# One pass over w7 per batch tile instead of one per pair of batch tiles

## The edit

Each batch tile now goes through all of w7 alone: a visit is (load of w7, batch tile), 60 visits for each of the four tiles, 240 in all, each with its own load of w7. `cross` is 128 columns wide. Only two groups (`AHEAD = 2`) are pooled before the first visit and six inside the visits; h of tiles 1 to 3 and their first factors arrive during the visits before them. Second factors are loaded once a visit in one transfer (two rows per partition of 128 values) instead of twice per round of 256. The label chunks of tiles 0, 1 and 2 are placed between w7 tiles, one about every 30 tiles, from 18 tiles after the end of batch tile 0. The copies of h are written to DRAM from ScalarE's queue instead of SyncE's. Some small buffers share memory.

```diff
+ROWS = HD + REP * DG
 assert MR * DG == TP and ROUNDS * DG * 2 == E
-HB = B // 2
-TILES = ROUNDS * TR - 1
+HALVES = 2 * ROUNDS
+VISITS = [(u, t, t + 1) for t in range(BT) for u in range(HALVES)]
 TH = TR // 2
 RAWS = 4
 CR = 8
+WIDE = P
+def visit_tiles(u):
+    return TH - (u == HALVES - 1)
+TILES = [(v, k) for v, (u, _, _) in enumerate(VISITS) for k in range(visit_tiles(u))]
+ENDS = np.cumsum([visit_tiles(u) for u, _, _ in VISITS]).tolist()
+BEGUN = np.concatenate([[0], np.cumsum([VISITS[v][2] - VISITS[v][1] for v, _ in TILES])])
+FIRST_VISIT = [min(v for v, (_, lo, hi) in enumerate(VISITS) if lo <= t < hi) for t in range(BT)]
+DONE = [max(x for x, (v, _) in enumerate(TILES) if VISITS[v][1] <= t < VISITS[v][2]) for t in range(BT)]
+def later(x, n):
+    return int(np.searchsorted(BEGUN, BEGUN[min(x, len(TILES))] + n))
...
+AHEAD = 2
+VECTOR, TENSOR = {}, {}
+def place_attention():
+    def vector(x, *step):
+        VECTOR.setdefault(x, []).append(step)
+    def tensor(x, *step):
+        TENSOR.setdefault(x, []).append(step)
+    def weighed(x, j, b):
+        vector(x, "weights", j, b)
+        tensor(later(x, 4), "sum", j, b)
+    def divided(x, j):
+        vector(x, "rden", j, 0)
+        tensor(later(x, 8), "transpose", j, 0)
+        if j % 2:
+            tensor(later(x, 16), "h", j // 2, 0)
+    x = 0
+    for j in range(AHEAD, GROUPS):
+        for b in range(NB):
+            size = 9
+            for n in range(GN):
+                vector(x + n * size // GN, "score", j, b * GN + n)
+            x += size
+            if j == AHEAD:
+                continue
+            if b == 0:
+                vector(x - 1, "max", j - 1, 0)
+            if b == 1:
+                weighed(x - 1, j - 1, 0)
+            if b in (2, 3):
+                weighed(x - 2, j - 1, 2 * b - 3)
+                weighed(x - 1, j - 1, 2 * b - 2)
+            if b == 4:
+                divided(x - 1, j - 1)
+    j = GROUPS - 1
+    vector(later(x, 4), "max", j, 0)
+    for b in range(NB):
+        weighed(later(x, 10 + 6 * b), j, b)
+    divided(later(x, 50), j)
+place_attention()
+H_AT = {t: min(x for x, steps in TENSOR.items() if ("h", t, 0) in steps) for t in range(1, BT)}
...
+def place_labels():
+    x = 0
+    for c in range(CHUNKS):
+        t = c // LC
+        x = later(x, 30) if c % LC else max(later(DONE[t], 18), later(x, 30))
+        if t == BT - 1 or later(x, 8) >= len(TILES):
             return
-        before = half + g - 1
-        if (b, pos) == (0, 10):
-            yield "max", before, 0
-        at = {(1, 10): 0, (2, 10): 1, (2, 11): 2, (3, 10): 3, (3, 11): 4}
-        if (b, pos) in at:
-            yield "weights", before, at[b, pos]
-        if (b, pos) == (4, 11):
-            yield "rden", before, 0
-    elif g == half:
-        before = GROUPS - 1
-        if y == 4:
-            yield "max", before, 0
-        if y in (8, 11, 14, 17, 20):
-            yield "weights", before, (y - 8) // 3
-        if y == 28:
-            yield "rden", before, 0
-def tensor_at(x):
-    for step, j, b in attention_at(x - 2):
-        if step == "weights":
-            yield "sum", j, b
-    for step, j, b in attention_at(x - 5):
-        if step == "rden":
-            yield "transpose", j, 0
-    for step, j, b in attention_at(x - 10):
-        if step == "rden" and j % 2:
-            yield "h", j // 2, 0
-LAB0, LABD = 20, 8
-TOWER = {124: (0, 0), 136: (0, 1), 204: (0, 2), 214: (0, 3), 224: (0, 4), 234: (0, 5), 286: (1, 0), 298: (1, 1)}
+        LABELS_AT[x] = c
+place_labels()
+LABEL_X = {c: x for x, c in LABELS_AT.items()}
+CHAIN, TOWER = {}, {}
+for t in range(BT - 1):
+    CHAIN[later(DONE[t], 4)] = (t, 0)
+    CHAIN[later(DONE[t], 9)] = (t, 1)
+for t in range(BT):
+    for half, steps in enumerate(((0, 1), (2, 3, 4, 5))):
+        c = LC * t + LC // 2 * (half + 1) - 1
+        if c in LABEL_X:
+            for n, step in enumerate(steps):
+                x = later(LABEL_X[c], 24 + 12 * n)
+                if t == 0:
+                    x = max(x, later(DONE[1], 60 + 24 * half + 12 * n))
+                if x < len(TILES):
+                    TOWER[x] = (t, step)
...
-        first = sb("first", [P, 2, TR, HB])
-        flat0, flat1 = (first[:, n, :, :].rearrange("p t n -> p (t n)") for n in range(2))
-        second = sb("second", [P, 2, 4, HB])
-        cross = sb("cross", [P, CR, HB])
+        first = sb("first", [P, BT, TR, P])
+        flat0, flat1 = (first[:, 2 * n:2 * n + 2, :, :].rearrange("p t k n -> p (t k n)") for n in range(2))
+        second = sb("second", [P, RAWS, 2, WIDE])
+        cross = sb("cross", [P, CR, WIDE])
...
-            def w7_half(w):
-                if w >= RAWS:
-                    sp.wait_ge(s_cf, tiles_through(w - RAWS))
-                r, s = divmod(w % (2 * ROUNDS), 2)
-                sp.dma_start(raw[:, w % RAWS, :], a["w7"][r, s]).then_inc(s_raw[w % RAWS], 16)
-            for w in range(RAWS):
-                w7_half(w)
-            def copies(ap):
-                return ap.unsqueeze(1).broadcast_to([ap.shape[0], DG, ap.shape[1]])
+            def w7_load(v):
+                if v >= RAWS:
+                    sp.wait_ge(s_cf, ENDS[v - RAWS])
+                r, s = divmod(VISITS[v][0], 2)
+                sp.dma_start(raw[:, v % RAWS, :], a["w7"][r, s]).then_inc(s_raw[v % RAWS], 16)
+            def second_load(v):
+                u, lo, hi = VISITS[v]
+                r, s = divmod(u, 2)
+                if v >= RAWS:
+                    sp.wait_ge(s_cr, ENDS[v - RAWS])
+                for t in range(lo, hi):
+                    if v == FIRST_VISIT[t]:
+                        sp.wait_ge(s_hp[t], 16 * HWRITES)
+                        sp.wait_ge(s_hc[t], 16 * HWRITES)
+                row, again = DG * (r + 1) + TP * s, HD + DG * DG * (r + 1) + TP * s
+                src = bass.AP(h_rows.tensor, row * B + lo * P, [[B, P], [(again - row) * B, 2], [1, (hi - lo) * P]])
+                sp.dma_start(second[:, v % RAWS, :, 0:(hi - lo) * P], src).then_inc(s_se[v % RAWS], 16)
+            for v in range(RAWS):
+                w7_load(v)
...
-            def round_loads(n):
-                more = n + 2 < 2 * ROUNDS
-                if more:
-                    w7_half(2 * n + 4)
-                    if n + 2 not in (ROUNDS, ROUNDS + 1):
-                        sp.wait_ge(s_cr, tiles_of_rounds(n + 1))
-                        second_plain(n + 2)
-                        second_copies(n + 2)
-                    w7_half(2 * n + 5)
-            for n in range(ROUNDS):
-                round_loads(n)
-                if n == 20:
-                    h_out(2)
-                if n == 25:
-                    h_out(3)
+            sp.wait_ge(s_hp[0], 16 * HWRITES)
+            first_plain(0, 0, 0, 0, DG)
+            second_load(0)
+            first_loads(0)
+            for v in range(1, RAWS):
+                second_load(v)
+            sent = 0
+            for v in range(RAWS, len(VISITS)):
+                second_load(v)
+                w7_load(v)
+                now, earlier = ENDS[v - RAWS], ENDS[v - RAWS - 1] if v > RAWS else 0
+                for t in range(1, BT):
+                    if earlier < later(H_AT[t], 8) <= now:
+                        h_out(t)
+                    if earlier < later(H_AT[t], 12) <= now:
+                        sp.wait_ge(s_hp[t], 16 * HWRITES)
+                        sp.wait_ge(s_hc[t], 16 * HWRITES)
+                        first_plain(t, 0, 0, 0, DG)
+                        first_loads(t)
+                if earlier < later(H_AT[BT - 1], 16) <= now:
                     sp.wait_ge(s_ws, NB * GROUPS)
                     sp.wait_ge(s_hx, BT)
-                if 25 < n < 29:
-                    for c in range(2 * (n - 26), 2 * (n - 25)):
-                        label_load(c)
-            sp.wait_ge(s_cr, TILES)
-            factors(1)
-            sp.dma_start(wt1, a["wt1"][0:K, :].rearrange("(c p) n -> p c n", p=KZ)).then_inc(s_top, 16)
-            sp.dma_start(wt1c, a["wt1"][K:K + CTX, :]).then_inc(s_top, 16)
-            sp.dma_start(ctxT, a["ctxT"]).then_inc(s_top, 16)
-            sp.dma_start(wt2, a["wt2"].rearrange("(c p) n -> p c n", p=P)).then_inc(s_top, 16)
-            sp.dma_start(wt3[:, :], a["wt3"]).then_inc(s_top, 16)
-            sp.dma_start(bt1[:, :], a["bt1"]).then_inc(s_top, 16)
-            sp.dma_start(bt2[:, :], a["bt2"]).then_inc(s_top, 16)
-            label_load(6)
-            label_load(7)
-            sent = SBUFS
-            for n in range(ROUNDS, 2 * ROUNDS):
-                round_loads(n)
-                done = TR * (n - ROUNDS + 1)
-                while sent < HALF and LAB0 + LABD * (sent - SBUFS + 1) + 4 <= done:
+                if now >= later(H_AT[BT - 1], 16) and sent < SBUFS:
+                    label_load(sent)
+                    sent += 1
+                if earlier < later(DONE[1], 1) <= now:
+                    sp.wait_ge(s_cr, DONE[1] + 1)
```

(269 more changed lines are left out.)

91 lines of the change are left out of this document (26 added, 65 removed).

## What the kernel has to compute

```python
mask = jnp.sign(jnp.sum(jnp.abs(x), axis=2))[..., None]
q1 = _attn_pool(x, mask, w1, b1, w2)      # exp score, softmax over 50, weighted sum
q2 = _attn_pool(x, mask, w3, b3, w4)
h = jnp.concatenate([q1, q2], axis=1) @ w5 + b5          # 512 x 300
f6 = h @ w6 + b6
iu, ju = jnp.triu_indices(E, k=1)
g = (v @ v.T)[iu, ju]
cross = h[:, iu] * h[:, ju] * g                          # 512 x 44850
f7 = cross @ w7 + b7                                     # w7: 44850 x 300, 54 MB
out8 = jnp.concatenate([f6, f7], axis=1) @ w8 + b8
return jnp.einsum('bu,bku->bk', out8, label_embedding)   # labels: 512 x 200 x 300, 123 MB
...
# then a three-layer tower over the 200 results and 16 context values: 216 -> 512 -> 256 -> 1
```

## Where the time went without the edit

| what | before |
|---|---|
| time, median of 3 runs | 1151.01 us (1148.67 to 1151.56) |
| profiled execution | 1147.82 us, span 1146.0 us |
| busy: TensorE, VectorE, GpSimd, ScalarE | 935.9, 774.0, 422.8, 261.1 us |
| chain that ended last: TensorE, GpSimd, DMA | 71%, 13%, 9% of the span |
| moved by DMA | 307.01 MB, mean 268 GB/s |
| VectorE, four cross tiles of 256 columns back to back | 1.66 us |
| TensorE, ten records of weighted sums (one batch of five rows) | 2.54 us |

### One profiled run, no edit

The page is one execution under the profiler, slowest core; times in us unless marked ns, Lnnn a source line. Parts: engine busy times, 40 slices in busy tenths (PEclk is TensorE's granted clock), DMA queues, the critical chain, the costliest instruction groups (busy, mean ns, idle before and its releaser), DMA issues.

```text
span 1146.0 us, 12573 instructions
## 1 busy us (share of the span) xinstructions
PE 935.9 (82%) x3730; PEld 698.8 (61%) x3730; DVE 774.0 (68%) x2720; ACT 261.1 (23%) x1029; POOL 422.8 (37%) x467
## 2 busy tenths in 40 slices
PE   1557565999999999999996999999999999941212
PEld 0235444777777777777774777777777777731211
DVE  4878625787586666434442698877998886489764
ACT  2554423031050140000000211030113020056543
POOL 7777777302614100000000533320623320089774
PEclk9777797999999999999997999999999999965555
DMA  8644549765665544444699579999998985999993
GB/s 256 207 119 118 144 125 285 250 214 197 202 235 184 182 163 166 136 144 167 235 389 362 218 294 383 381 387 365 367 388 354 379 326 175 389 426 428 426 427 127
DMA packets 81978, 307.01 MB, mean 268 GB/s; under 512 B 9455, under 2 KB 48901, under 8 KB 71670
## 3 DMA queue, kind: packets, MB, share of 16 engines
q1 hardware_dynamic: 72310, 275.48, 63.8%
q0 software_dynamic: 9600, 30.73, 9.5%
HBM read 303.20 MB, written 2.98 MB: 267 GB/s over the span
## 4 chain that ended last, share of the span: by engine, by line
PE 71%; POOL 13%; DMA 9%; DVE 3%; issue 3%; ACT 1%; SPq 0%; POOLq 0%; DVEq 0%; ACTq 0%
PE acc L935 62%; POOL stream L504 8%; PE xp L891 6%; DMA stream<-in_lab 6%; POOL stream L516 3%; DMA first<-h_plain 2%; DVE cross L610 1%; PE xp L912 1%; DVE junk L550 1%; DVE stream L670 1%; DMA stream<-in_pair,idx 1%; PE xp L994 0%; POOL raw L516 0%; PE acc L952 0%; PE xp L984 0%
## 5 line engine op out<-in xcount | busy, mean ns | idle before, releaser
L935 PE MATMUL acc<-raw,cross 125*128 125x300 f32 x2872 | 737.0, 418 | 27.5 <-DVE cross L610 27.5
L935 PEld LDWEIGHTS acc<-raw,cross 125*128 125x128 f32 x2872 | 547.7, 191 | 207.3 <-issue 30.5
L610 DVE SCALAR_TENSOR_TENSOR cross<-first,g,second 125x256 f32<-125x256 f32 x718 | 365.8, 531 | 256.2 <-PE acc L935 210.9
L516 POOL TENSOR_TENSOR stream<-stream,o 128x300 f32<-128x300 f32 x174 | 145.5, 871 | 495.4 <-DVE o L653 374.4
L504 POOL DMA_INDIRECT stream<-in_pair,idx x200 | 204.9, 1025 | 169.8 <-PE xp L891 109.0
L550 DVE SCALAR_TENSOR_TENSOR junk<-stream,wsc 128x300 f32<-128x300 f32 x400 | 168.6, 472 | 32.0 <-DMA stream<-in_pair,idx 31.9
L670 DVE CUSTOM_DVE_ANT_0 stream<-stream,xp 128x300 f32<-128x300 f32 x366 | 145.0, 461 | 13.0 <-DMA stream<-in_lab 12.8
L891 PE MATMUL xp<-stream,early 128*128 128x301 f32 x400 | 117.9, 450 | 36.8 <-DVE early L582 36.8
L891 PEld LDWEIGHTS xp<-stream,early 128*128 128x128 f32 x400 | 81.6, 206 | 69.5 <-DVE early L582 41.2
L789 ACT ACTIVATE stream<-stream 128x300 f32<-128x300 f32 x174 | 76.4, 441 | 132.8 <-POOL stream L516 132.8
L693 ACT ACTIVATE xp<-stream 128x300 f32<-128x300 f32 x200 | 84.8, 424 | 68.1 <-DMA stream<-in_pair,idx 61.8
(11 more groups left out here) (81 smaller groups left out, 360.2 us busy)
## 6 DMA issues: line engine op xcount, KB each, us to landing
raw<-in_w SPq DMA_DIRECT2D x120, 900.0 KB, 4.9
stream<-in_lab SPq DMA_DIRECT2D x54, 1500.0 KB, 12.0
second<-h_plain SPq DMA_DIRECT2D x60, 256.0 KB, 5.5
second<-h_copies SPq DMA_DIRECT2D x60, 256.0 KB, 5.8
early<-in_lab SPq DMA_DIRECT2D x9, 1500.0 KB, 11.2
spare<-in_lab SPq DMA_DIRECT2D x8, 1500.0 KB, 10.5
raw<-in_lab SPq DMA_DIRECT2D x6, 1500.0 KB, 24.9
first<-in_lab SPq DMA_DIRECT2D x3, 1500.0 KB, 25.8
```

The costliest lines, as they stand in the source:

```text
L516: ins = pool.tensor_tensor(sl, sl, o8[:, t % 2, :], ALU.mult)
L610: dve.scalar_tensor_tensor(cross[0:TP, x % CR, :], first[0:TP, h, k, :], g[0:TP, TR * r + k:TR * r + k + 1], second[0:TP, par, place, :], ...
L935: ins = pe.matmul(acc[:, 2 * h + s, 0:E], cross[0:TP, x % CR, s * P:(s + 1) * P], raw[0:TP, w % RAWS, cols], start=False, stop=n == TILES ...
```

## A guess before measuring

The prediction took the DMA to bind after 354 us (start 120, then six attention groups); 780 us for 333 MB, up to 81 for short packets and 10 for the last tower gave 1,144 to 1,215. Forecast 1,200 us, range 1,140 to 1,245.

## On the chip

The edit cost 7.9% of the run time.

| | before | after |
|---|---|---|
| time, median | 1151.28 us (1148.67 to 1152.04, 4 runs) | 1240.49 us (1239.35 to 1248.17, 4 runs) |
| profiled execution, its span | 1147.82, 1146.0 us | 1239.35, 1237.6 us |

The kernel became slower: the ratio of after to before is 1.079, 95% interval 1.075 to 1.084. 1,240 us lies within the forecast range, near its upper end; the forecast rise of 49 us was 89 us.

The account below looks back on a forecast made before the run.

Parts of the forecast that it names:

- That a visit asks for more than the DMA moves: Six-tile visit: 3.03 us of TensorE against 0.92 MB of w7 and 0.13 MB of second factors, 347 GB/s; with labels 448.
- That the first multiply comes 62 us sooner: Start: multiplies wait for two gather groups instead of four, 31 us a group, so the first comes near 120 us.
- That VectorE isn't the limit: Cross tiles in the multiplies: a half-wide cross should cost under 0.3 us, so VectorE does not bind.
- That the DMA is full from 354 us on, at 427 GB/s and up to 81 us more for short packets: After six groups of attention: the other 333 MB take 780 us, plus up to 81 us for 50,000 short packets.
- The strongest way to the other side: Whole kernel: short packets cost nothing extra, placing hides loads, TensorE alone binds, ending near 1,125 us; faster was given 0.12.

## Review

### Why the prediction was right in direction and too low in size

**Main cause.** The kernel took 1,240 us instead of 1,151 because w7 is read four times instead of twice. With the label loads spread in both, the kernel with full w7 loads took 1241.1 us and with half-size loads, which bring w7's bytes back to those of before, 1163.4 us: the bytes cost 78 us of the 90 by which the kernel with full loads was slower than before on that chip (1150.6 us). The same 110.6 MB added to the old schedule as unused copies cost 85 us (1147.7 to 1233.1). In the changed kernel the DMA is 100% busy at 390 GB/s from 420 to 1040 us, and TensorE does 3.4 multiply records a microsecond instead of 4.1.

**That a visit asks for more than the DMA moves: right.** The forecast had a visit at 3.03 us of TensorE and 1.05 MB from the DMA, with labels 448 GB/s. In the full stretch 170 w7 loads went out in 620 us, 3.65 us a visit. Chunks placed every 50 tiles instead of 30 brought the end of the multiplies 38 us earlier and lengthened the tail by 39: the total of the DMA's work counted, not its place.

**That the first multiply comes 62 us sooner: right, and a little small.** It came 72 us sooner, at 112 us. The forecast took 31 us for each of two groups of gathers, where 119 us for four make 30; what gave the other 10 us wasn't tested. In the forecast the added bytes eat this gain up. The runs show that it would have been lost even without them: with half-size loads and spread labels the kernel is still 13 us slower than before (1163.4 against 1150.6). Its last multiply ends at 995 us, only 7 us before that of the old kernel, and its tail is 21 us longer. Where the 72 us went: two more groups are pooled between the multiplies, 100 records of sums at 0.254 us and their transposes and h, some 33 us; the tail costs 21; the rest are smaller gaps, less the stop in the middle that is gone. By the count of records about half of these gaps lie in the pooling stretch (below): from 112 to 400 us TensorE did 1,079 records where some 1,175 would fit at 4.08 a microsecond, 24 us' worth. They weren't taken apart one by one.

**That VectorE isn't the limit: right for most of the label stretch, wrong in the pooling stretch.** The cost of a narrow cross was rightly put under 0.3 us, and with half-size w7 loads TensorE was busy 497.59 of 500 us. But while groups are pooled, VectorE does 45 crosses at 0.265 us and 50 scores at 0.39 for each group, VectorE was busy 207 of the 232 us from 122 to 354, and the chain from 112 to 168 us is over 90% VectorE. These are three steps of the chain after 112 us, and then TensorE's wait from 125 to 400 us:

```profile
114.50 0.78 DVE junk L578 x4
115.28 0.53 DVE cross L635 x2
115.81 0.40 DVE junk L578 x3
```

```profile
PEld acc L956 <- DVE cross L635: 34.5, 60, 1.3
```

A group took 42 us while pooling went on (the h of two groups came at 238.6 and of the next two at 322.0 us), not 39. It changed the sum little: the first 270 tiles were still through at about 354 us, as forecast, because the 8 us that they took longer had been gained at the start.

**That the DMA is full from 354 us on, at 427 GB/s and up to 81 us more for short packets: the step that was mis-sized.** The forecast's sum for what follows 354 us was 790 to 871 us, 10 of it for the last tower, and its 1,200 us leave 846; measured were 884. Three terms were off. First, the DMA was not full yet at 354 us: from 354 to 420 us it moved 233 GB/s, since the label loads wait for the gather's buffers and so for the h of the last batch tile; at 390 GB/s the 10 MB that were missed cost 26 us. From 1040 to 1073 us it fell to 273 GB/s, since the next label chunk goes to a w7 buffer, which costs 10 us more. Second, the end was longer: the last label load lands at 1219 us and the kernel ends 19 us later, not 10. The two gaps and the end make 45 us; but against the upper sum of 871 only some 12 of them remain, because the tail ran at 427 GB/s and not at the mean of 387 (15 us), 328 MB were left at 354 us and not 333 (14 us), and the full stretch moved 390 GB/s (5 us). Third, the short packets were priced far too high as such. Read from one stretch, all busy time beyond the bytes was put on the short packets, 26 ns each; the kernel in which two runs of 512 bytes were merged into one gained 13 us, 6.8 ns for each packet saved, or 9.5 if only those are counted that fell into the full stretch. That the full rate came out right, 387 GB/s forecast and 390 measured, is luck: the rest of the loss isn't the merged packets'. With 1,024-byte packets the mean was still only 400 GB/s. Part of what is missing are short stretches at the changes of batch tile in which the DMA wasn't full (87% to 98%); why the full pieces stay at 409 and not at 427 is open.

The Trainium skill, page "DMA: Bandwidth & Descriptors", section "Why small descriptors are slow (HBM only)", puts a fixed overhead of about 3 cycles on each packet and 32 bytes of descriptor on each operation. By its figures that is an estimate of some 5 ns at 850 MHz; the 6.8 to 9.5 ns found here are somewhat more. The same page of the Trainium skill, section "Measured (HBM→SBUF, 128 partitions, SWDGE, issued from GpSimd)", gives 425 GB/s for a transfer of 16 MB on a single core; this case's tail, in loads of 1.5 MB one behind the other from SyncE's queue, ran at 427.

**The burst of label loads: not foreseen, and free here.** Eight label loads, one in each of eight visits running, raised the landing time of half-size w7 loads from 3.6 to 12.7 us and cost 22 us when the DMA had room (1185.4 with them, 1163.4 spread). In the complete kernel spreading them changed nothing (1241.1 against 1240.5 us), as it should be if the time there is the DMA's.

**The strongest way to the other side, that the placing hides the loads and TensorE alone binds (1,125 us):** it did not come. Even with half the w7 bytes and spread labels the kernel took 1,163 us.

### What to carry to other kernels

Before work is cut so that an operand is read more often, divide the bytes of one step by its compute time and compare this with the highest rate that the profile shows for that mix of transfers; here 448 GB/s stood against 390. An earlier start is worth only what its moved work doesn't take back: add the moved sums and products to the stretch that they move into, and count what is left behind the last step. Once the DMA was full, moving its loads about gave nothing (1243.7 and 1241.1 against 1240.5 us); halving w7's bytes gave 55 us, and 78 with the label loads spread, and 30,720 packets fewer gave 13. Filling the stretches where the DMA still had room is the way that wasn't tried.

### What the runs showed of the hardware

The narrow cross tiles showed something that was not expected. When a new batch tile's labels begin, several chunks are already there and GpSimd runs its products back to back. Chain of the kernel with half-size w7 loads in such a place (start us, us, what), and GpSimd's timeline in the same stretch:

```profile
767.28 0.38 DVE stream L685
...
767.67 4.32 DVE cross L636 x6
...
772.67 4.27 DVE cross L636 x6
...
777.63 5.04 DVE cross L636 x6
```

```profile
769.26 2.51 POOL L545 TENSOR_TENSOR early<-early,o 128x300 f32<-128x300 f32 x3
771.73 2.52 POOL L545 TENSOR_TENSOR spare<-spare,o 128x300 f32<-128x300 f32 x3
774.21 9.95 POOL L545 TENSOR_TENSOR stream<-stream,o 128x300 f32<-128x300 f32 x12
```

The crosses alone, in the same kernel, first while GpSimd is idle and then beside its products:

```profile
core 0: us, DVE busy (x), PEclk, DMA share, GB/s
750.00:762.00 12.00, 8.25 (x26) 1.00 0.82 276
...
774.00:783.00 9.00, 9.00 (x12) 1.00 0.66 230
```

While GpSimd's products (0.83 us each) run, a cross tile of 128 columns takes 0.72 us (4.32 for six); it takes 0.32 between 750 and 762 us and 0.265 back to back. Both operands of the cross lie in SBUF. VectorE's own label products, whose second operand is in PSUM, kept their 0.38 us in the same place. TensorE, which takes a tile in 0.505 us, is then starved: from 774 to 783 us it got 28 records done where 36 would fit. The Trainium skill, page "SBUF — State Buffer", section "SBUF: two separate sides", says that of a VectorE instruction with two SBUF inputs and a GpSimd instruction that reads SBUF, the one that starts first keeps a shared pair of ports for its whole length and the other waits. That the crosses slow down and the products from PSUM don't agrees with it. The amount doesn't quite: taking turns by whole instructions would cost about 0.265 + 0.83 = 1.1 us a pair, and GpSimd's products were as long beside the crosses (0.83 us) as in the tail without them (0.82). No run here moved GpSimd's products away, so the cause is the page's, not shown.

A cross of 256 columns takes 0.415 us back to back and one of 128 columns 0.265: halving the width saves 36%, so twice as many cost 0.115 us more a pair, 83 us for 718 pairs. VectorE's busy time rose by 133 us, from 774 to 907; how much of the rest is the interference above wasn't separated.
